# Two value products moved to other slots, and the last two attention iterations rearranged, in a fused transformer block

### Which function is being tuned?

```python
x = rmsnorm(x, rms_weight) * (1 + scale(c)) + shift(c)       # c: quantised condition, 16 x 256
h = ada_norm(x, cond, ln1_g, ln1_b, ada1_w, ada1_b)          # layer norm, then scale and shift by sequence
q, k, v = (split_heads(h @ w + b) for w, b in ((wq, bq), (wk, bk), (wv, bv)))
q, k = rotary(q), rotary(k)
attn = softmax(where(mask, q @ k.T / sqrt(16), -inf))        # 16 heads, 256 x 256 each
x = x + merge_heads(attn @ v) @ wo + bo
h = ada_norm(x, cond, ln2_g, ln2_b, ada2_w, ada2_b)
return x + gelu(h @ ff_w1 + ff_b1) @ ff_w2 + ff_b2
```

### Which lines change?

In every iteration the fourth quad's product of the sequence before (`mix(b - 1, odd, 3)`) goes from the end of slot 1 to the end of slot 0, and the second quad's (`mix(b, par, 1)`) from slot 4 to slot 5; ScalarE's copy of the fourth quad's result goes ahead of the copies of the first stacks. In iteration 14 the norm of sequence 0 is cut in two and both parts come later in VectorE's and GpSimd's order, ScalarE's `exp` of slots 3 and 4 come ahead of other work, and the output projection of sequence 12 leaves for iteration 15, behind slot 0. In iteration 15 the output projection of sequence 13 and the third part of `ff1` change places. After the pipeline VectorE instead of GpSimd forms the remainders of the first gelu results. At the start GpSimd's second half of the split of w2 comes later, and TensorE gets four filler matmuls (128x128) in iteration -1.

```diff
@@ GpSimd, iteration
                 if isinstance(f, int) and f == 1:
                     w2_lower(slice(0, MF // 2))
-                    w2_lower(slice(MF // 2, MF))
...
-                if last(b + 1):
-                    rstd2(0)
...
+                if isinstance(f, int) and f == 1:
+                    w2_lower(slice(MF // 2, MF))
...
                         g.tensor_tensor(w1[:, 1, k], w1_raw[:, k], w1[:, 0, k].bitcast(F32), ALU.subtract).then_inc(pool_setup, 1)
+                        if k == 1:
+                            rstd2(0)
@@ GpSimd, behind the pipeline
             scale_mixed(NB - 2)
-            g_lower(0, 0, 0)
-            g_lower(0, 0, 1)
             on_lower(NB - 2)
-            g_lower(0, 0, 2)
             h2_lower(2, 0)
-            g_lower(0, 0, 3)
             scale_mixed(NB - 1)
@@ ScalarE, iteration
+                mix_out(b - 1, 1 - par, 3)
                 stack(s, 1 - par, 1, 0, 0)
                 exp(b, 1)
                 stack(s, 1 - par, 1, 0, 1)
-                mix_out(b - 1, 1 - par, 3)
                 stack(s, 1 - par, 1, 1)
...
-                on_upper(b - 2)
+                if not last(b + 1):
+                    on_upper(b - 2)
                 exp(b, 3)
+                if last(b + 1):
+                    on_upper(b - 2)
                 mix_out(b, par, 0)
...
                 hi(f, 0)
+                exp(b, 4)
                 if last(b + 1):
...
                     nc.scalar.copy(w1[:, 0, 0], w1_raw[:, 0]).then_inc(act_setup, 1)
-                exp(b, 4)
@@ VectorE, iteration
-                if last(b + 1):
-                    norm2(0)
                 if last(b):
+                    residual(b - 3)
                     h2_upper(0, 0)
                     norm2(1)
...
                 maxima(s, 5)
+                if last(b + 1):
+                    norm2_stats(0)
...
                 maxima(s, 6)
+                if last(b + 1):
+                    norm2_apply(0)
...
-                residual(b - 2, mb[2] if last(b) else None)
+                if not last(b + 1):
+                    residual(b - 2, mb[2] if last(b) else None)
...
             def norm2(n):
+
+                norm2_stats(n)
+                norm2_apply(n)
+
+            def norm2_stats(n):
...
+            def norm2_apply(n):
+
+                if live(n):
                     wait(dve, rstd2_ready, n + 1)
@@ VectorE, behind the pipeline
-            g_upper(0, 0, 0)
-            g_upper(0, 0, 1)
+            def split_g(i):
+
+                g_upper(0, 0, i)
+                dve.wait_ge(g_hi, i + 1)
+                m = slice(2 * i, 2 * i + 2)
+                v.tensor_tensor(g_l[:, 0, m, :], g_f[i], g_h[:, 0, m, :].bitcast(F32), ALU.subtract).then_inc(g_ready, 1)
+
+            split_g(0)
+            split_g(1)
             invert(NB - 1)
-            g_upper(0, 0, 2)
+            split_g(2)
             h2_upper(2, 0)
-            g_upper(0, 0, 3)
+            split_g(3)
@@ TensorE, iteration
                     scores(b, par, p)
                     scores_for_max(s, odd, p)
-                    if p == 1:
+                    if p == 0:
                         mix(b - 1, odd, 3)
-                    elif p and p % 2 == 0:
-                        mix(b, par, p // 2 - 1)
+                    elif p in (2, 5, 6):
+                        mix(b, par, (2, 5, 6).index(p))

                 attend(0)
                 if last(b):
                     maxima_t(b, b, 1)
+                    project_out(b - 1, b - 3)
...
+                if isinstance(b, int) and b == -1:
+                    keep_warm(4)
                 project_qk(b, f, par, 0)
...
                 attend(5)
                 if last(b):
-                    ff1(0, 0, 2)
+                    project_out(b, b - 2, mb[2])
...
                 attend(6)
                 if last(b):
-                    project_out(b, b - 2, mb[2])
+                    ff1(0, 0, 2)
                 stack(b, f, 0, 1)
                 attend(7)
                 if last(b):
                     ff1(0, 0, 3)
-                else:
+                elif not last(b + 1):
                     project_out(b, b - 2)
```

### Where does the old version spend its time?

The page is one execution under the profiler, slowest core; times in us unless marked ns, Lnnn a source line. Parts: engine busy times, 40 slices in busy tenths (PEclk is TensorE's granted clock), DMA queues, the critical chain, the costliest instruction groups (busy, mean ns, idle before and its releaser), DMA issues.

```text
span 585.6 us, 15463 instructions
## 1 busy us (share of the span) xinstructions
PE 548.8 (94%) x5575; PEld 453.4 (77%) x5575; DVE 407.9 (70%) x716; ACT 362.0 (62%) x666; POOL 364.5 (62%) x455
## 2 busy tenths in 40 slices
PE   7688989999999999999999997888999999999997
PEld 6566666777677767767767775568999999999997
DVE  7867878888888888888888876536544455554531
ACT  6343788878888887887887876673334333333331
POOL 3575455655755755666575555439667776777764
PEclk9897999999999999999999998999999999999999
DMA  8400012122222212212211111121010001000101
GB/s 264 153 1 19 3 57 76 40 78 74 60 74 75 66 46 74 74 46 74 66 61 52 59 58 40 57 75 39 20 37 19 18 18 36 18 18 18 36 19 37
DMA packets 34894, 31.56 MB, mean 54 GB/s; under 512 B 7266, under 2 KB 33522, under 8 KB 34852
## 3 DMA queue, kind: packets, MB, share of 16 engines
q1 hardware_dynamic: 34852, 30.99, 16.6%
HBM read 17.61 MB, written 12.85 MB: 52 GB/s over the span
## 4 chain that ended last, share of the span: by engine, by line
PE 63%; POOL 15%; issue 9%; DVE 8%; ACT 4%; POOLq 0%; DMA 0%; DVEq 0%; ACTq 0%
PE mb L1024 27%; PE s L1024 23%; PE po L1024 7%; POOL qk L460 3%; ACT prob L585 2%; PE mb L1131 2%; POOL tok L503 2%; DVE nmax L840 2%; POOL tok L504 2%; PE mb L1274 1%; POOL onT L418 1%; PE mb L1141 1%; POOL stk L544 1%; POOL onf L407 1%; POOL X L443 1%
## 5 line engine op out<-in xcount | busy, mean ns | idle before, releaser
L840 DVE TENSOR_REDUCE nmax<-s 128x4 f32<-128x1024 f32 x128 | 155.9, 1218 | 19.1 <-PE s L1024 18.9
L585 ACT ACTIVATE prob<-s 128x1024 f32<-128x1024 f32 x128 | 132.0, 1032 | 35.0 <-PE s L1024 32.9
L1024 PE MATMUL s<-stk 64*128 64x256 f32 x1024 | 103.4, 311 | 13.8 <-ACT prob L585 8.5
L1024 PEld LDWEIGHTS s<-stk 64*128 64x128 f32 x1024 | 71.8, 186 | 41.2 <-issue 17.7
L1024 PE MATMUL mb<-w,stk 128*128 128x256 f32 x768 | 100.8, 280 | 2.1 <-POOL stk L544 2.1
L1024 PE MATMUL s<-hT,tok 128*128 128x256 f32 x744 | 100.6, 285 | 0.0
L1024 PEld LDWEIGHTS mb<-w,stk 128*128 128x128 f32 x768 | 95.1, 188 | 2.7 <-POOL stk L544 2.7
L1024 PEld LDWEIGHTS s<-hT,tok 128*128 128x128 f32 x744 | 93.4, 190 | 0.5 <-issue 0.4
L1024 PE MATMUL mb<-wqkv,hT 128*128 128x512 f32 (+1 forms) x384 | 80.7, 353 | 1.6 <-POOL hT L447 1.6
L608 ACT CAST stk<-mb 128x512 fp32r<-128x512 f32 x128 | 70.2, 589 | 18.9 <-PE mb L1131 18.7
L1024 PEld LDWEIGHTS mb<-wqkv,hT 128*128 128x128 f32 x384 | 60.6, 195 | 11.0 <-POOL hT L447 1.7
(11 more groups left out here) (140 smaller groups left out, 845.8 us busy)
## 6 DMA issues: line engine op xcount, KB each, us to landing
mixed<-oT SPq DMA_DIRECT2D x32, 256.0 KB, 2.2
X<-in_x SPq DMA_DIRECT2D x16, 256.0 KB, 3.1
on<-mixed SPq DMA_DIRECT2D x32, 128.0 KB
rbc<-rsums SPq DMA_DIRECT2D x32, 128.0 KB
out<-rot SPq DMA_DIRECT2D x16, 256.0 KB, 2.1
prob<-in_ada SPq DMA_DIRECT2D x2, 512.0 KB, 5.8
oT<-in_w SPq DMA_DIRECT2D x1, 1024.0 KB, 9.3
w_raw<-in_w SPq DMA_DIRECT2D x1, 1024.0 KB, 7.3
```

The lines of the kernel that those rows point to most:

```text
L585: nc.scalar.activation(prob[:, (p // 2) % 2, 2 * (p % 2):2 * (p % 2) + 2].rearrange("p j t n -> p (j t n)"), s2[:].rearrange("p j t n -> p ...
L840: v.tensor_reduce(dst[:, 8 * u:8 * u + 2, :, i:i + 1], s1[:], AX.X, ALU.max, negate=True).then_inc(maxed, 1)
L1024: return nc.tensor.matmul(o, lhs, rhs, start=start, stop=stop, skip_group_check=True)
```

### How fast was the old version?

| what | value |
|---|---|
| time, median of 3 runs | 589.96 us (588.3 to 590.77) |
| the profiled execution's own time | 587.39 us |
| its span | 585.6 us |
| busy PE / PEld / DVE / ACT / POOL | 548.8 / 453.4 / 407.9 / 362.0 / 364.5 us |
| PE share of the chain that ended last | 63% |
| PE busy, 240 to 270 us (middle of the attention part) | 28.55 of 30 us, granted clock 1.00 |
| PE busy, 330 to 360 us | 27.17 of 30 us, granted clock 1.00 |
| PE busy, 360 to 390 us | 26.54 of 30 us, granted clock 0.94 |
| PE busy, 390 to 420 us | 26.23 of 30 us, granted clock 1.00 |
| PE busy, 450 to 500 us (feed-forward part) | 50.00 of 50 us, granted clock 1.00 |
| PE busy, 30 to 60 us (filling of the pipeline) | 25.00 of 30 us, granted clock 0.89 |
| one value product (`mix`, 16 matmuls) in the timeline | 1.07 us |
| one `exp` | 1.03 us |

### What did the forecast say?

TensorE was taken to bound both pipelines, so only its waits and clock could give time back. Steady iterations 1 us, the last two 5.5 net and the start 0.5 made 589.96 - 7 = 583 us, range 577 to 589.5.

### Faster or slower?

Change in run time: -1.6%.

| what | before | after |
|---|---|---|
| time, median of 4 runs | 589.13 us (587.45 to 590.77) | 579.63 us (579.09 to 581.73) |
| the profiled execution's own time | 587.39 us | 581.73 us |
| its span | 585.6 us | 579.9 us |

The kernel after takes 0.9844 of the time before, 95% interval 0.9814 to 0.9874, so 1.56% or 9.2 us less.

What follows compares the result with a forecast made beforehand.

Steps and rivals of the forecast that it cites:

- The tail, forecast 5.5 us net: Around the last two iterations: 7.8 us saved on waits, remainders and clock, against about 2 us of new cost; net 5.5 us.
- The two waits for maxima, 2.6 us: Last two iterations: these waits come from the norm standing between the maxima and go when it moves behind later maxima.
- The transposes' wait of 1.6 us: Last two iterations: TensorE's wait ahead of the transposes, 1.6 us, should go with the earlier projection.
- GpSimd's remainders, 2.1 us: Around the last two iterations: TensorE's 2.1 us wait for these remainders was counted as saved, since VectorE forms them instead.
- The clock gives 1.5 us back: After the waits for maxima the clock fell and one projection took 2.66 us for 1.66; with neighbours some 1.5 us return.
- A new cost of about 2 us: Last two iterations: the norm delays the last maxima and TensorE loses the projection that covered them, about 2 us.
- Exponential waits of 3.0 us stay: Last two iterations: slot 1 of iteration 15 has no filler, so 3.0 us of waits for exponentials stay.
- The steady iterations, forecast 1 us: Steady iterations: the two moved value products together save 0 to 3 us, called 1 us.
- adds no work ahead of the transposes that wait for GpSimd's remainders: Steady iterations: the product moved from slot 4 to 5 already stood ahead of those transposes, so their wait stays.
- The other half of the step: Steady iterations: the product moved to slot 0 covers the first exponential's wait, but most of the gain returns in slot 1.
- The start, forecast 0.5 us: Start of the kernel: the filler matmuls may give 0.5 us.

### Why was the prediction right, and which terms were off?

**The cause.** The kernel after is 1.56% faster (1.26 to 1.86), 9.2 us, and two groups of edits make nearly all of it. One is the new order of the last two iterations and what follows them: with it alone the kernel took 0.84% (0.55 to 1.14) or 5.0 us less, as TensorE had waited there for maxima, transposes and exponentials because of the order in which the other engines did their work. The other is the second quad's value product, moved from slot 4 to slot 5 of every iteration: alone it gave 0.89% (0.59 to 1.18), and 0.56% (0.30 to 0.81) together with the product moved to slot 0; an iteration fell from 20.81 to 20.60 us. Which of the two is larger is not told apart. The start alone gave 0.20% (-0.11 to 0.51), not told apart from nothing. The ratios for the tail, both products and the start multiply to 0.9841, and the whole change measured 0.9844; with some 0.3% of uncertainty in each, so close an agreement is partly luck.

**Waits and clock.** The mean granted clock of each timed execution is on record, and it moves with the time: the kernel before took 587.57 to 588.16 us in the five executions at 0.985 and 589.97 to 592.15 us in the seven at 0.977. Of the whole change the execution at 0.985 took 581.73 us, about 6 us less than the kernel before at that clock; the two at 0.988 took 579.16 and 580.10 us, 7 to 8 us less than the one traced before at 0.988 (587.39 us). So by estimate 6 to 8 of the 9.2 us remain at an equal clock, and the rest goes with a clock that was higher on average, 0.988 in the four executions after against 0.981 in the 38 of the kernel before that were timed beside the experiments. These are few executions, and where within them the clock was gained is not shown.

**The size.** 583 us was forecast, 7 us off 589.96; 579.63 us was measured, inside the range of 577 to 589.5. The direction was right, and so was the tail's size. The shortfall of the forecast lies in the steady iterations.

**The tail, forecast 5.5 us net: right in sum, partly by luck.** With the tail alone changed the kernel took 5.0 us less (3.2 to 6.7). The forecast's terms for waits come to 4.3 us (2.6, 2.1 and 1.6, less 2), and in that kernel's trace TensorE's waits between 335 and 420 us fell by 3.0 us, from 9.7 to 6.7. What the waits lack, the clock seems to have given. (With the 1.5 us for the clock the terms make 5.8, not 5.5.)
- The two waits for maxima, 2.6 us, go when the norm moves behind the later maxima: right. With that part alone changed they fell to 0.2 us and the time by 0.58% (0.39 to 0.77), though the waits for exponentials rose by 1.0 us.
- The transposes' wait of 1.6 us goes with the earlier projection: right; it is absent in every kernel that has the move.
- GpSimd's remainders, 2.1 us, go to VectorE: wrong. TensorE waits 1.7 us for VectorE's remainders instead, a saving of 0.4 us.
- The clock gives 1.5 us back: not seen at the place that was named. In the traces before and after the granted clock between 360 and 370 us was 0.83 and 0.66. The fall behind the waits for maxima went, and another came behind a new wait; there the output projection took 2.44 us against a usual 1.69. But over the timed executions the mean granted clock was 0.985 with the tail alone changed (six) and 0.981 before (24 beside them). At 0.985 two of the six took 584.57 and 585.38 us, and three of the 24 took 587.57 to 587.75, so 2.7 us less at an equal clock; by estimate some 2 of the 5 us go with the clock.
- A new cost of about 2 us because the norm comes late: right. TensorE waits for the normalised rows of sequence 0, 2.8 us in the trace after and 1.8 us with only the tail changed. GpSimd's order is part of the reason: it takes both halves of w1's remainders, 4.76 us, ahead of the inverse deviation, for which VectorE waited 1.53 us in the one trace and 0.53 us in the other. The rows themselves then take 1.66 us that no projection covers any more. How much another order on GpSimd would give back was not tried.
- Exponential waits of 3.0 us stay: right in the kernel after (3.3 us). But with the projections moved and the norm left where it was they fell to 1.8 us, a gain that the forecast had not seen and that is spent again in the whole change.

Either half of the tail alone gave more than half of the sum: 0.58% for the norm and 0.65% (0.47 to 0.83) for the projections and remainders, against 0.84% for both. In the traces they lean on the same projection, which can cover either the norm or an exponential. The missing 2.2 us fit the new wait of 1.8 us, but they are no larger than the uncertainty of the three times together, so that the halves fail to add up is not shown by the times.

**The steady iterations, forecast 1 us: mis-sized, it is 3.3 us.** With the two products alone moved the time fell by 0.56% (0.30 to 0.81), with only the one moved to slot 5 by 0.89%. The step that failed: the product moved from slot 4 to slot 5 "adds no work ahead of the transposes that wait for GpSimd's remainders", so nothing would change. That wait did stay in the main (3.2 us in ten iterations before, 2.5 after). But it was one wait alone, and slot 5 had two more limits. It was 1.62 to 1.8 us long, and the next scores could not come before the exponential's turn of some 1.6 us (from the start of the scores to the end of the exponential, 114.81 to 116.37); and the scores for maxima in slot 6 stood still for 0.2 us until VectorE had reduced those of slot 5. Slot 4, 3.46 us long, had more work than its exponential needed. With the product in slot 5 the three slots take 7.41 us instead of 7.63, and with this one move and no other the iteration was as short as with both, 20.60 us against 20.81. The second limit is the larger one: slot 6 fell from 2.47 to 2.28 us, 0.19 of the 0.22, while slots 4 and 5 together only went from 5.16 to 5.13.
The other half of the step was right: the product moved to slot 0 removed the wait for the first exponential there, and slots 0 and 1 together gained only 0.05 us, 1.69 + 2.45 us before and 2.26 + 1.83 after. The copy into the stacks and the second exponential behind it now come later on ScalarE (TensorE waits some 0.24 us for the copy in slot 1).

**The start, forecast 0.5 us.** The times cannot size it: 0.20% with an interval that holds zero. The trace shows the 1.4 us wait for the remainders of `hT` gone and iteration -1 shorter by 1.8 us with the start alone changed (0.9 us or more against other kernels with the old start: 18.7 against 19.7 to 20.7). In the trace after, the clock fell one iteration later, and iteration 0 took 21.76 us for 20.58; two kernels with the old start had a fall there as well, so it is not shown to come from the new one.

**What stays open.** The falls of the clock lie at other places in other traces, and the two traced executions lay 2.1 us above and 1.7 us below their kernels' medians. So the share of the clock in the 9.2 us is known only by the estimate above, and so is the rank of the two main causes: at a granted clock of 0.985 the move to slot 5 alone took 583.67 and 583.74 us, 4.0 us less than before, and the tail alone 2.7 us less. Whether the move to slot 0 costs time in the last iterations was not tested either.

### What carries over to other kernels?

When slots are gated by a round trip through another engine, compare each slot's TensorE work with that round trip, and with every other engine that must finish before the next slot (here the reduction of the maxima); then move filler from slots with more work than they need to slots with less. Between slots 0 and 1, where one gave back what the other gained, the move was worth 0.05 us. When a chain is moved behind later work to free one wait, look for what will cover its new place: two rearrangements that each use the same filler may not add up (here 3.4 and 3.8 us alone, 5.0 together). And before sizing a small gain from two traces, ask where each traced execution lies in its kernel's spread: here the traces before and after showed a tail 1.1 us shorter, and the timed runs of the tail's edits alone 5.0. A mean clock recorded for each execution lets executions at the same clock be compared.

### What did the runs show of the hardware?

In two of the eight traces TensorE's clock fell in an iteration of the steady kind, in an otherwise busy stretch. In the kernel with the projections moved and the norm left in place, slot 1 of one early iteration took 3.74 us for its usual 2.46, and the granted clock between 104 and 108 us was 0.66:

```profile
104.34 0.94 PE L1038 MATMUL s<-stk 64*128 64x256 f32 x8 [0.37 <-ACT prob L581]
105.21 1.93 PE L1038 MATMUL po<-prob,val 128*32 128x256 f32 x16
```

The value product takes 1.93 us for 1.07, near the double that the lower of the two clock levels (1.2 and 2.4 GHz) would make of it, and a few matmuls later the speed is back; one such fall costs some 1.3 us. TensorE had waited 0.37 us for an exponential just before, and 0.79 us a slot earlier. The kernel with only slot 4's product moved had the same in an iteration at 82 us (slot 1 of 3.78 us, granted clock 0.57 between 82 and 86 us). But such waits do not foretell a fall by themselves: in the kernel before the same two waits stand in the iteration that starts at 80.58 us, and the product behind them keeps its 1.07 us:

```profile
80.58 0.74 PE L1024 MATMUL s<-stk 64*128 64x256 f32 x8 [0.79 <-ACT prob L585]
...
82.20 0.94 PE L1024 MATMUL s<-stk 64*128 64x256 f32 x8 [0.37 <-ACT prob L585]
83.07 1.07 PE L1024 MATMUL po<-prob,val 128*32 128x256 f32 x16
```

The other six traces, two of them with the product in slot 0, have no fall from iteration 1 to iteration 13, so whether the move to slot 0 prevents some of them stays open.
The Trainium skill, page "TensorE: Matmul & The Clock Gate", section "What's actually happening", says that "the default state is throttled, and activity releases the throttle"; the rows above agree in so far as the speed came back while TensorE worked without a break, from the product of 1.93 us at 105.21 us on. That the clock fell behind waits of 0.79 and 0.37 us in one trace and not in another is shown by the rows alone.
